# A four-layer graph network, two graphs a core: x of graph 0 in two transfers, the edge factors as full rows, and new orders of every engine's work list

## The diff under test

The load of x of graph 0 becomes two transfers of two tiles each, with a semaphore each, and ScalarE makes its hi part in two instructions; a product of adj with x waits only for the half that it reads. The edge factors are loaded as full rows (16 partitions x 896 floats) in place of two floats for each of 112 rows, and the product that used the first with a broadcast now takes the full tile, in place. VectorE writes its zeros first and makes the edge product after the lo part of the first `at` tile. TensorE runs the edge terms behind the first product with x. ScalarE's first `warm_table` is gone from the head of its list and stands ahead of `x3_first` of graph 1. All six lists have a new order. What each stage computes stays the same. The diff, its order lists cut:

```diff
@@ -91,6 +91,7 @@
 
 MEMSETS = 5 * GRAPHS + 2
 AT_PARTS = ((range(0, 1), range(1, 2), range(2, 3), range(3, 4)), (range(0, HT), range(HT, T)))
+X_PARTS = ((range(0, HT), range(HT, T)), (range(0, T),))
 PARTS_BEFORE = (0, len(AT_PARTS[0]))
 KD = 36
 KD_RIGHT = 64
@@ -240,7 +241,7 @@
 
         edge_w_sb, edge_sb = (graph[k].hid[0:REL].rearrange("p k n -> p (k n)")[:, 0:NREL * C]
                               .rearrange("p (r c) -> p r c", r=NREL) for k in range(2))
-        edge_f_sb, edge_ones = sb("edge_f", [REL, NREL, 2]), sb("edge_ones", [REL, P])
+        edge_ones = sb("edge_ones", [REL, P])
 
         def tiles(bank):
             return bank.rearrange("p (t c) -> p t c", t=T)
@@ -319,7 +320,8 @@
 
         at_loaded = [each(f"at_loaded{g}_", len(AT_PARTS[g])) for g in range(GRAPHS)]
         a_loaded = each("a_loaded", len(AT_PARTS[1]))
-        x_loaded, x_lo_done = each("x_loaded", GRAPHS), each("x_lo_done", GRAPHS)
+        x_loaded = [each(f"x_loaded{g}_", len(X_PARTS[g])) for g in range(GRAPHS)]
+        x_lo_done = each("x_lo_done", GRAPHS)
         w_back_loaded = each("w_back_loaded", len(LOADS))
         dve_step, pool_step = sem("dve_step"), sem("pool_step")
 
@@ -350,14 +352,16 @@
             def a_load(part):
                 adjacency_load(graph[1].a_in, adj, 1, AT_PARTS[1][part], a_loaded[part])
 
-            def x_load(g):
-                sp.dma_start(graph[g].x_in, x[g].rearrange("(t p) c -> p t c", p=P)).then_inc(x_loaded[g], 16)
+            def x_load(g, part):
+                t = slice(X_PARTS[g][part][0], X_PARTS[g][part][-1] + 1)
+                sp.dma_start(graph[g].x_in[:, t], x[g].rearrange("(t p) c -> p t c", p=P)[:, t])\
+                    .then_inc(x_loaded[g][part], 16)
 
             def consts_load():
                 sp.dma_start(const_sb[:], consts).then_inc(s["consts_loaded"], 16)
 
             def edges_load(k):
-                sp.dma_start(*((edge_w_sb, edges[0]), (edge_f_sb[:], edges[1][:, :, 0:2]))[k]).then_inc(s["edges_loaded"], 16)
+                sp.dma_start(*((edge_w_sb, edges[0]), (edge_sb, edges[1]))[k]).then_inc(s["edges_loaded"], 16)
 
             def w_rel_load():
                 sp.dma_start(w_raw[:, 0:NRELW], weights[:, 0:NRELW]).then_inc(s["w_rel_loaded"], 16)
@@ -389,10 +393,11 @@
                     .then_inc(s["stored"], 16)
 
             run([
-                (edges_load, 0), (edges_load, 1), (at_load, 0, 0), (x_load, 0), (consts_load,), (at_load, 0, 1),
-                (at_load, 0, 2), (at_load, 0, 3), (a_load, 0), (at_load, 1, 0), (w_gcn_load,), (x_load, 1),
-                (w_rel_load,), (bias_rows_load,), (w_back_load, 0), (a_load, 1), (rel_b_load,), (at_load, 1, 1),
-                (w_back_load, 1), (w_back_load, 2), (store, 0, 0), (store, 0, 1), (store, 1, 0), (store, 1, 1)])
+                (at_load, 0, 1), (edges_load, 0), (consts_load,), (at_load, 0, 0), (at_load, 0, 3),
+                (edges_load, 1), (at_load, 0, 2), (x_load, 0, 0), (x_load, 0, 1), (w_rel_load,), (w_gcn_load,),
+                (at_load, 1, 0), (x_load, 1, 0), (bias_rows_load,), (at_load, 1, 1), (a_load, 0),
+                (w_back_load, 0), (a_load, 1), (w_back_load, 1), (w_back_load, 2), (rel_b_load,), (store, 0, 0),
+                (store, 0, 1), (store, 1, 0), (store, 1, 1)])
             sp.wait_ge(s["stored"], 2 * 16 * GRAPHS)
 
 
@@ -500,7 +505,8 @@
                     .then_inc(s[NORM_DONE[k]], 1)
 
             def x_and_bias(g):
-                pool.wait_ge(x_loaded[g], 16)
+                for loaded in x_loaded[g]:
+                    pool.wait_ge(loaded, 16)
                 pool.wait_ge(s["rel_b_loaded"], 16)
                 nc.gpsimd.tensor_tensor(graph[g].x_bias, graph[g].x_in, rel_b, ALU.add).then_inc(s["x_bias_done"], 1)
 
@@ -584,13 +590,13 @@
...
-                (constants,), (idents,), (vectors,), (gin_diagonal,), (x_and_bias, 0), (gcn_fold,), (x_and_bias, 1),
...
+                (idents,), (constants,), (vectors,), (x_and_bias, 0), (gcn_fold,), (x_and_bias, 1), (w_gcn_lo,),
+                (norm_power, 0, 0), (norm_power, 1, 0), (weights_lo, 3), (weights_lo, 4), (gin_diagonal,),
...
@@ -627,9 +633,10 @@
                 for t in AT_PARTS[1][part]:
                     adjacency_hi(b.a_hi, b.a_in[:, t], 1, 0, t).then_inc(s["a_hi_done"], 1)
 
-            def x_hi(g):
-                act.wait_ge(x_loaded[g], 16)
-                hi_from(graph[g].x[0], graph[g].x_in, SX).then_inc(s["x_hi_done"], 1)
+            def x_hi(g, part):
+                t = slice(X_PARTS[g][part][0], X_PARTS[g][part][-1] + 1)
+                act.wait_ge(x_loaded[g][part], 16)
+                hi_from(graph[g].x[0][:, t], graph[g].x_in[:, t], SX).then_inc(s["x_hi_done"], 1)
 
             def w_rel_hi():
                 act.wait_ge(s["w_rel_loaded"], 16)
@@ -850,28 +857,30 @@
-                (warm_table,), (at_hi, 0, 0), (x_hi, 0), (at_hi, 0, 1), (relation_rows,), (at_hi, 0, 2),
-                (at_hi, 0, 3), (a_hi_first, 0), (a_hi_first, 1), (a_hi_first, 2), (at_hi, 1, 0), (a_hi_first, 3),
-                (x_hi, 1), (a_hi_last, 0), (w_rel_hi,), (sum_rows, 0), (atx_hi, 0), (ax_hi, 0), (bias_rows,),
-                (w_back_hi, 0), (w_back_hi, 1), (a_hi_last, 1), (at_hi, 1, 1), (atx_hi, 1), (w_back_hi, 2),
-                (ax_hi, 1), (sum_rows, 1), (w_gcn_hi,), (x1_hi, 0), (w_back_hi, 3), (bias_rows_hi,), (w_back_hi, 4),
-                (p1_hi, 0, 0), (p1_hi, 0, 1), (g1_hi, 0, 0), (g1, 0, 0), (g1_hi, 0, 1), (g1, 0, 1), (w_back_hi, 5),
...
+                (at_hi, 0, 0), (at_hi, 0, 1), (at_hi, 0, 2), (x_hi, 0, 0), (at_hi, 0, 3), (x_hi, 0, 1),
+                (a_hi_first, 0), (a_hi_first, 1), (w_rel_hi,), (relation_rows,), (a_hi_first, 2),
+                (a_hi_first, 3), (at_hi, 1, 0), (ax_hi, 0), (x_hi, 1, 0), (bias_rows,), (sum_rows, 0),
+                (atx_hi, 0), (at_hi, 1, 1), (w_back_hi, 0), (a_hi_last, 0), (a_hi_last, 1), (sum_rows, 1),
+                (w_back_hi, 1), (ax_hi, 1), (w_back_hi, 2), (atx_hi, 1), (w_back_hi, 3), (w_gcn_hi,),
+                (bias_rows_hi,), (w_back_hi, 4), (x1_hi, 0), (w_back_hi, 5), (p1_hi, 0, 0), (p1_hi, 0, 1),
...
+                (h1_hi, 0, 0), (h1_sum_hi, 0), (warm_table,), (x3_first, 1), (x3T_copy, 0), (x3T_hi, 1),
...
@@ -908,7 +917,7 @@
 
                 v.memset(edge_ones[:], 1.0).then_inc(s["edge_scaled"], 1)
                 dve.wait_ge(s["edges_loaded"], 2 * 16)
-                v.tensor_tensor(edge_sb, edge_w_sb, edge_f_sb[:, :, 0:1].to_broadcast([REL, NREL, C]), ALU.mult)\
+                v.tensor_tensor(edge_sb, edge_w_sb, edge_sb, ALU.mult)\
                     .then_inc(s["edge_scaled"], 1)
 
             def w_rel_lo():
@@ -970,12 +979,12 @@
 
             def x_lo_first():
                 first = graph[0]
-                dve.wait_ge(s["x_hi_done"], 1)
+                dve.wait_ge(s["x_hi_done"], 2)
                 lo_from(first.x[1], first.x_in, first.x[0], SX).then_inc(x_lo_done[0], 1)
 
             def x_lo_last():
                 last = graph[GRAPHS - 1]
-                dve.wait_ge(s["x_hi_done"], GRAPHS)
+                dve.wait_ge(s["x_hi_done"], 3)
                 lo_from(last.x[1], last.x_in, last.x[0], SX).then_inc(x_lo_done[GRAPHS - 1], 1)
 
             def xT_copy(g):
@@ -1285,45 +1294,49 @@
-                (zero_products,), (edge_product,), (at_lo, 0, 0), (zero_biases,), (x_lo_first,), (at_lo, 0, 1),
-                (xT_copy, 0), (relation_rows_hi,), (at_lo, 0, 2), (a_lo_first, 0), (at_lo, 0, 3), (a_lo_first, 1),
-                (relation_ranks,), (a_lo_first, 2), (a_lo_first, 3), (at_lo, 1, 0), (sum_cols, 0), (x_lo_last,),
-                (a_lo_last, 0), (w_rel_lo,), (atx_lo, 0), (ax_lo, 0), (xT_copy, 1), (shift_rows,),
-                (relation_max, 0, 0), (a_lo_last, 1), (relation_max, 0, 1), (at_lo, 1, 1), (relation_max, 0, 2),
-                (sum_cols, 1), (relation_sum_first, 0), (atx_lo, 1), (ax_lo, 1), (relation_max, 0, 3),
-                (relation_sum_last, 0), (norm_variance, 0, 0), (relation_max, 1, 0), (relation_max, 1, 1), (x1, 0),
...
-                (w_back_lo, 1), (norm_variance, 1, 1), (norm_root, 1, 1, 0), (norm_root, 1, 1, 1),
-                (norm_root, 1, 1, 2), (norm_root, 1, 1, 3), (norm_root, 1, 1, 4), (hidden_lo_last, 0),
-                (norm_root, 1, 1, 5), (norm_root, 1, 1, 6), (norm_root, 1, 1, 7), (y3, 0), (x2, 1), (y3_stats, 0),
-                (x2_lo, 1), (norm_variance, 0, 2), (norm_root, 0, 2, 0), (norm_root, 0, 2, 1), (norm_root, 0, 2, 2),
-                (norm_root, 0, 2, 3), (norm_root, 0, 2, 4), (norm_root, 0, 2, 5), (norm_root, 0, 2, 6),
-                (norm_root, 0, 2, 7), (w_back_lo, 2), (x3_last, 0), (agg_lo, 1), (tap_sums_lo, 0), (tap_sums_lo, 1),
-                (x3T_lo, 0), (w_back_lo, 7), (hidden_lo_last, 1), (y3, 1), (y3_stats, 1), (norm_variance, 1, 2),
-                (norm_root, 1, 2, 0), (norm_root, 1, 2, 1), (norm_root, 1, 2, 2), (norm_root, 1, 2, 3),
```

(115 more changed lines are left out.)

68 lines of the change are left out of this document (6 added, 62 removed).

## The computation

```
x = LN(x + max_r(A_r @ (x @ W[r,:F] + W_edges[r] @ W[r,F:])) + b)   # A_r: adj, adj, shift, their transposes, eye
h = bn1(x);  o = bn2(lrelu(adj @ h @ w1 + b1))
x = LN(x + lrelu(adj @ o @ w2 + b2) + adj @ h @ w_skip + b_skip)
x = LN(x + relu(((1 + eps) * x + adj @ x) @ W1 + b1) @ W2 + b2)
c = relu(bn(conv17(relu(bn(conv1(x))))) + x)          # 17 taps along the nodes
s = x @ w_se.T + b_se;  n = exp(-dist(s)) @ relu(x @ w_msg.T + b_msg)
x = LN(GRU([c, n], x))
```

## Baseline

| what | value |
|---|---|
| device time, median of 3 runs | 126.67 us |
| the three runs | 127.93, 126.67, 126.64 us |
| span of the profiled execution, slowest core | 125.5 us |
| spans of the 8 cores | 123.9 to 125.5 us |
| TensorE busy | 110.0 us (88%) |
| VectorE busy | 96.5 us (77%) |
| ScalarE busy | 77.8 us (62%) |
| GpSimd busy | 53.9 us (43%) |
| share of TensorE in the chain that ended last | 63% |
| DMA | 7.50 MB, nearly all in the first quarter of the span |

### Its profile

The page is one execution under the profiler, slowest core; times in us unless marked ns, Lnnn a source line. Parts: engine busy times, 40 slices in busy tenths (PEclk is TensorE's granted clock), DMA queues, the critical chain, the costliest instruction groups (busy, mean ns, idle before and its releaser), DMA issues.

```text
span 125.5 us, 2315 instructions; the slowest of 8 cores (123.9 to 125.5 us)
## 1 busy us (share of the span) xinstructions
PE 110.0 (88%) x770; PEld 67.7 (54%) x770; DVE 96.5 (77%) x272; ACT 77.8 (62%) x175; POOL 53.9 (43%) x103
## 2 busy tenths in 40 slices
PE   6929999999999999999867789999999999999510
PEld 2305864565655545635543349885678555468300
DVE  1345799999999978797999984949644498579992
ACT  4038497972408458569586589078999564365452
POOL 8009880840141040552940007894799985000000
PEclk9985599999999999999999999999999999999975
DMA  0989999950000000000000000000000000000014
GB/s 19 178 222 315 285 296 322 347 190 11 0 3 8 0 0 0 0 0 0 5 0 0 0 0 8 0 0 0 0 5 0 0 0 5 0 0 0 0 48 122
DMA packets 4991, 7.50 MB, mean 60 GB/s; under 512 B 482, under 2 KB 2786, under 8 KB 4852
## 3 DMA queue, kind: packets, MB, share of 16 engines
q1 hardware_dynamic: 4980, 7.36, 19.7%
HBM read 6.83 MB, written 0.52 MB: 59 GB/s over the span
## 4 chain that ended last, share of the span: by engine, by line
PE 63%; DVE 17%; ACT 5%; DMA 5%; POOL 3%; issue 2%; SPq 1%; ACTq 0%; DVEq 0%
PE psum L1351 20%; PE psum L1341 7%; PE psum L1342 6%; PE psum L1346 5%; PE psum L1347 5%; DMA row<-in_x_dram 5%; PE psum L1429 3%; DVE stats L1002 2%; PE psum L1388 2%; PE psum L1372 2%; PE psum L1335 2%; DVE row L1066 2%; PE psum L1337 2%; PE psum L1336 2%; PE psum L1757 1%
## 5 line engine op out<-in xcount | busy, mean ns | idle before, releaser
L1346 PE MATMUL psum<-h_hi,w_hi 128*128 128x256 f16 (+1 forms) x52 | 11.8, 273 | 0.0
L1347 PE MATMUL psum<-h_hi,w_lo 128*128 128x256 f16 (+1 forms) x52 | 11.7, 272 | 0.0
L417 POOL TENSOR_TENSOR w_lo<-w_raw,w_hi 128x512 f16<-128x512 f32 (+2 forms) x5 | 6.2, 1247 | 12.8 <-ACT w_hi L601 7.3
L695 ACT ACTIVATE pair_hi<-row,shift,rstd 128x128 f16<-128x128 f32 x16 | 6.6, 482 | 6.4 <-POOL shift L499 5.1
L1341 PE MATMUL psum<-at_hi,pair_hi 128*128 128x512 f16 x24 | 9.1, 380 | 1.2 <-ACT pair_hi L695 0.7
L417 POOL TENSOR_TENSOR a_lo<-a_in,a_hi 128x512 f16<-128x512 f32 x8 | 9.5, 1219 | 0.5 <-ACT a_hi L601 0.5
L1351 PE MATMUL psum<-at_hi,pair_lo 128*128 128x512 f16 x32 | 9.2, 379 | 0.0
L1342 PE MATMUL psum<-at_lo,pair_hi 128*128 128x512 f16 x24 | 9.1, 379 | 0.0
L1066 DVE TENSOR_REDUCE row<-psum 128x128 f32<-128x896 f32 x8 | 8.6, 1081 | 0.4 <-PE psum L1351 0.2
L1187 DVE SCALAR_TENSOR_TENSOR a_in<-psum,at_in 128x512 f32<-128x512 f32 x8 | 5.4, 684 | 3.4 <-ACT psum L795 3.3
L1372 PE MATMUL psum<-zeros 128*128 128x512 f16 x16 | 6.9, 585 | 1.2 <-DVE zeros L902 1.2
(11 more groups left out here) (259 smaller groups left out, 361.1 us busy)
## 6 DMA issues: line engine op xcount, KB each, us to landing
w_raw<-in_weights_dram SPq DMA_DIRECT2D x1, 1088.0 KB, 15.5
at_in<-in_adjT_dram SPq DMA_DIRECT2D x4, 256.0 KB, 6.5
a_in<-in_adj_dram SPq DMA_DIRECT2D x2, 512.0 KB, 9.7
at_in<-in_adjT_dram SPq DMA_DIRECT2D x2, 512.0 KB, 10.9
w_raw<-in_weights_dram SPq DMA_DIRECT2D x1, 642.0 KB, 12.2
row<-in_x_dram SPq DMA_DIRECT2D x2, 256.0 KB, 8.6
out_dram<-row SPq DMA_DIRECT2D x4, 128.0 KB, 2.0
w_raw<-in_weights_dram SPq DMA_DIRECT2D x1, 448.0 KB, 11.6
```

Source lines behind the costliest of these rows:

```text
L417: return nc.gpsimd.tensor_tensor(dst, src, hi, ALU.subtract)
L695: nc.scalar.activation(dst[:, t], src[:, t], ACT.Identity, scale=b.rstd[k][:, t:t + 1], bias=b.shift[k][:, t:t + 1]).then_inc(s[done], 1)
L1346: nc.tensor.matmul(dst, weights[0], hi, start=start, stop=False)
L1347: nc.tensor.matmul(dst, weights[1], hi, start=False, stop=False)
```

## Expected

The prediction took TensorE to set the pace, busy for 110.0 of 125.5 us. It summed 0 for the head, -1.0 and -0.3 us for the middle, taking 126.67 to 125.4 us, range 123.9 to 127.3.

## Timing with the edit

The edit cost 5.0% of the run time.

The changed kernel takes 133.59 us (median of 4 runs, 133.16 to 134.02), the kernel before 127.16 us (4 runs beside it, 126.64 to 127.93). The ratio is 1.050, with a 95% interval of 1.046 to 1.054. Ratios in this document leave out slow runs, those more than 1.5% above the fastest of their kernel or with one half of the chip over 1% slower than the other, while medians, ranges in us and profiles are of all runs.

A forecast was written before the change was run, and what follows sets the result against it.

The forecast's parts named there:

- The head: Start of the kernel, until graph 0's x is worked on: ends 1 us earlier to 1.5 us later, most likely even.
- The delay of x: In the head: x, asked for last of graph 0's loads, lands perhaps 1 to 2 us later, partly covered by transposes.
- VectorE was named as a help: Head: VectorE, nearly full from 15 to 45 us, gets its first A tiles a little earlier; no separate size given.
- The 1.0 us in front of the bias product of the third layer: Middle: low weights come two steps earlier on VectorE, removing TensorE's 1.12 us wait; counted as 1.0 us gained.
- 0.3 us for the low part of x3 behind the third norm: Middle: low half of transposed x3 goes ahead of the tap sums' low parts on VectorE; about 0.3 us gained.
- late lists: Late stretch where TensorE is full: the lists exchange neighbours there, and were given no gain.
- The counter-case: x arrives 2 us later, edge products run at half clock, VectorE eats the middle's gain: about 128.2 us; slower by over 1%: 0.18.

The follow-up runs named there:

- the three neighbours back as before: Changed kernel with VectorE's low gin weights later (behind p2's low part and y2's statistics) and ScalarE's hidden values ahead of their hi part, as before: 133.44 us, ratio 1.048.

## Afterwards

### Why the prediction was wrong

The changed kernel is slower by 5.0% because the clock of TensorE falls to 0.50 in the head and stays there for 10.2 us in some of the cores, and the slowest core sets the time. The number that shows it: with ten zero products in the hole ahead of the first transpose of A and nothing else changed, the ratio to the kernel before went from 1.050 to 1.005 (0.9996 to 1.0105; 1.014 by the medians of all runs, as two of the ten still had one core at 131.4 or 131.8 us), and in the profiled execution the falls in the head were gone.

**The head was taken as even, from 1 us earlier to 1.5 us later. This is the step that failed.** The forecast saw the hole of 2.6 us, the clock of 0.50 behind it and the edge products that move behind the first product with x. It priced the edge products by their duration alone and took the length of the fall as given. The hole is not longer than before (2.45 us in the slowest core, 2.63 before). But the low clock lasted 10.2 us there and not 6.8, and the edge products took 3.35 us and not 1.77. The first product of the relations started at 26.5 us in place of 24.2, comparing the slowest cores of the two kernels. The delay of x, forecast at 1 to 2 us, doesn't account for it: the first product with x starts 1.8 us later there (11.57 against 9.73), but without a wait, and the hole now stands ahead of the first transpose of A, which waits for the tiles of A transposed. Nor does the latest data make the slowest core: the core whose first transpose starts last, at 10.34 us, takes 127.8 us, and the two at 131.3 and 131.4 us start theirs at 9.65 and 9.75.

**VectorE was named as a help and was the way in which the head is paid for.** It was busy for 4.98 and 4.97 of 5 us from 15 to 25 us before, and for 2.82 and 3.09 us in the slowest core after. From 25 to 48 us it is full again (at least 4.83 us of every 5), so what it lost there it never got back: the last maximum over the relations starts 5.1 us later (47.98 against 42.87), more than double the 2.37 us that TensorE lost up to the relations. Where the clock holds, TensorE reaches the relations 0.85 us earlier than a core of the kernel before that also keeps its clock, and at the last maximum nothing of it is left. Both fit a head that VectorE binds.

**The 1.0 us in front of the bias product of the third layer was right, and was given back one stage later.** The product starts 1.0 us sooner after the last maximum (20.7 to 19.7 us). But the hi part of the second hidden half, made by ScalarE in a row of four instructions, comes no sooner, and TensorE waits 1.11 us for it. In cores without a fall the stage from the bias product to the transpose of x3 is 1.4 us longer than before (9.8 against 8.4), so from the last maximum on 0.4 us is lost, not 1.0 won. The forecast took the last wait of one instruction as the gain and didn't ask for the next one. The forecast's 0.3 us for the low part of x3 behind the third norm can't be told apart in the traces, where it lies among the late lists below. Putting these neighbours back costs about 1.0 us at the full clock, so in the new lists they are worth having.

**A second fall was not foreseen.** Around the moved wait the clock falls in six of eight cores, for 3.4 us, and the stage takes 11.05 us in the slowest core against 9.8 in one that keeps its clock: 1.2 us. With the three neighbours back as before, no core of the profiled execution falls there, and yet the time was 133.4 us, because the fall in the head still set the slowest core.

**The late lists were given nothing, and moved 0.6 us to the good** in the cores that keep their clock (from the transpose of x3 to the last transpose of y4, 47.45 to 46.83 us).

**The counter-case named a part of the mechanism and a quarter of its size.** "The edge products run at the half clock behind it" stood in it, at 128.2 us, 1.5 us above the 126.67 it started from, where 6.4 us were measured. It lacked that the clock also stays low for longer, and that the metric takes the worst of eight cores. That is what makes a fall in two cores of eight count in full: the median core of that execution took 126.5 us, the slowest 131.4. In four runs of the changed kernel 13 of 32 spans of cores were above 129 us, in ten runs of the filled one 2 of 80, in 20 of the kernel before none of 160.

What stays open is what sets the length of a fall, and why two of the ten runs with the hole filled still had a core at a mean clock of 0.93. In the profiled execution of the changed kernel the edge products start 1.5 and 1.6 us after the fall in the two cores that fall for 10.2 us, and 3.0 to 3.4 us after it in the three that fall for 3.4 us behind holes of 2.61 to 3.10 us. With the edge products five stages later no core of the profiled execution fell for longer than 6.8 us. Both fit that they hold the clock down. But in another run of that kernel one core had a mean clock of 0.916, as low as the lowest of the changed kernel (0.918), and with the edge products in front one core of eight fell for 10.2 us, behind a hole of 3.5 us. Both experiments changed other waits as well.

That the falls in the head need the hole is shown, by filling it. Its length doesn't decide, as the core with the longest, 3.17 us, didn't fall. That the edge products make the falls long is supported and not shown. One core fell 4.8 us behind its hole, after the edge products and a wait of 0.61 us. Which part the new order of the loads has in the hole was not tried.

Two statements of the Trainium skill bear on this, both on the page "TensorE: Matmul & The Clock Gate". In "What's actually happening" it says that the monitor behind the clock runs on freely and is not set back when a kernel starts. The traces fit that: in one execution, with one program, the cores fell for 0, 3.4 or 10.2 us in the head, though their holes also differed, from 1.74 to 3.17 us. Its Part 4, "PE-mode transpose", says that a transpose doesn't count as a busy TensorE in the way that a product does. The traces are divided on it: the slowest core ran 24 transposes among 38 instructions from 9.75 to 20.9 us, was recorded as busy throughout, and had 0.50 from 10.6 to 20.8 us. But in the core whose hole was 3.10 us, 8 of the 11 instructions between the hole and the edge products were transposes too, and its clock was back after 3.4 us. No run here takes the transposes away.

### What to carry to other kernels

A wait of the engine with a gated clock is not priced by its length. Look at the granted clock of every core before and after the hole, at what runs first behind it, and at which engine starves while it is slow. A reordering that ties at the full clock can lose 5% on eight cores, because the slowest of them is the time. When a wait is to be removed, find what the same engine would wait for next: here 1.1 us moved one stage on. And put filler only where it ends before the data can come, for filler behind slow small products became the delay itself.

### What the hardware showed that was not expected

- Products with 16 rows (16x512, float32) ran for 3.35 us while TensorE was recorded as busy, and the clock did not rise in them; ten full products of zeros behind them in one core still took 4.45 us, where they take 2.33 at the full clock.
- At the start of a kernel the profile shows a granted clock of 1.00 although products run at half speed: ten products of zeros of 512 columns took 4.22 us from 1.18 us on in the kernel before. The half level is visible only in the durations until the first change is recorded.
- In the profiled executions of both kernels and all experiments, every fall before the tail lasted 3.4, 6.8 or 10.2 us.
- The longest hole is not the longest fall: in one execution a hole of 3.17 us was followed by no fall, holes of 2.61 to 3.10 us by falls of 3.4 us, and holes of 2.37 and 2.45 us by falls of 10.2 us.
- TensorE need not stand still for long in one piece: around 70 us waits of 0.35, 1.11 and 0.69 us between short products came with a fall in six of eight cores, while waits of 1.12, 0.34 and 0.68 us in the kernel before came with none.
